# Row-maximum units of an attention dealt unevenly over its key steps, and two products and a sum issued together every four key steps

## The chip, the core and the metric

The kernel runs on one core of a Trainium2 chip. The time is the device time of one execution in microseconds (us); smaller is better. Five engines work side by side, each through its own list of instructions in order, and wait for one another by semaphores: TensorE (PE; its weight loads, PEld, overlap its matmuls), VectorE (DVE), ScalarE (ACT), GpSimd (POOL) and SyncE (SP, which issues the DMAs).

## The reference

Two layers on x of 2 x 2048 x 512. The first is a running mean with a feed-forward part; the second, where the change lies, is a transformer block with a relative position bias:

```
qh = q.reshape(Bb, n, N_HEADS, hd)
kh = k.reshape(Bb, n, N_HEADS, hd)
vh = v.reshape(Bb, n, N_HEADS, hd)
scores = jnp.einsum('bqhd,bkhd->bhqk', qh, kh) / np.float32(np.sqrt(hd))
bias = rel_table[_rel_bucket(n)]
scores = scores + jnp.transpose(bias, (2, 0, 1))[None]
attn = jax.nn.softmax(scores, axis=-1)
ctxv = jnp.einsum('bhqk,bkhd->bqhd', attn, vh).reshape(Bb, n, hid)
```

with 2 batches, 16 heads of 32 and n = 2048.

## The kernel before

The program is a row of stages with barriers between them. The change is in `attention`, which works through 16 head pairs n (`PAIRS`); the set of buffers is u = n mod 3. The scores of a pair are computed twice.

First, one or two pairs ahead, for the row maxima: 128 **units** e (`UNITS`). A unit is one matmul of 128 queries against 512 keys (`unit` on TensorE, L1109) and one reduction of the result over the keys on VectorE (`unit` there: L1231, or L1227 with the band added, where the bias is not constant). After the last unit of a pair, `maxima` turns the maxima into two rows that are laid into q by DMA, so that the second scores come out with the maximum subtracted.

Second, in **key steps** t = 0 to 63 (`STEP`): four blocks qc of 512 queries, 16 key tiles of 128 in each. A key step has two score matmuls, one a head (`scores`, L1115), for the 22 steps near the diagonal an add of the band on VectorE (`add_band`, L1252, 128 to 384 columns wide; `segment(t)` says which), and two exponentials on ScalarE (L1194) into a ring of eight steps. Over two key steps (a duo) there is a **product** with v (`product`, L1125: four matmuls of 32 output columns side by side, which the trace shows as two halves of four), and an add of the two steps on GpSimd (L1293); over four key steps (a quad) a **sum** of the exponentials (`total`, L1135, of the same form).

PSUM has eight banks: three for the scores in turn (`st`), three for the units (`s1`), one for the products and one for the sums. So the score matmul number i waits for the exponential of number i - 3, and unit e waits for the reduction of unit e - 3 (`RB = 3`).

The order is written out by hand on each engine. TensorE's, in a key step: score, unit, score, unit; after every odd step a product, after every second even step a sum. VectorE's: add, unit, add, unit. ScalarE copies the products and sums of a query block out (`take_products`, `take_sums`) two and three steps into the next. The units of pair 0, and 16 of pair 1, come ahead of the loop over pairs; from key step 56 on (`EARLY = 8`) the units are those of the pair after next.

Of the kernel before, what the change touches and what calls it, by code (L numbers as in the profile page):

```python
# [943 lines left out]
def attention(nc, g):  # L944
# [7 lines left out]
    with ctx:  # L952
# [6 lines left out]
        PAIRS = B * H1 // 2  # L959
        PB = H1 // 2  # L960
        SETS = 3
        NQC = S // CH
        STEP = NQC * QB
        UNITS = 2 * QB * NCH
        PER = UNITS // STEP
        EARLY = 8
        LOOPS = (PAIRS - 2) // SETS
        RB = 3
# [54 lines left out]
        def segment(t):  # L1023

            qc, kt = t // QB, t % QB
            lo, hi = max(kt - 1, 4 * qc), min(kt + 1, 4 * qc + 3)
            return (lo, hi) if lo <= hi else None
# [3 lines left out]
        for t in range(STEP):  # L1031
            ADDS.append(n_adds)
            n_adds += 2 if segment(t) else 0

        def units_of(n, u, t):

            ahead, at = (1, t + EARLY) if t < STEP - EARLY else (2, t + EARLY - STEP)
            if isinstance(n, int) and n + ahead >= PAIRS:
                return []
            return [(n + ahead, (u + ahead) % SETS, PER * at + i) for i in range(PER)]  # L1040

        TAKE_AT = {(c + 1) * QB + 2: c for c in range(NQC - 1)}

# [58 lines left out]
        @block.tensor  # L1102
        def _(pe):
            def unit(n, u, e):
                a, qt, kc = e // (QB * NCH), e // NCH % QB, e % NCH
                if e == 0:
                    pe.wait_ge(qk_in[u], (n // SETS) * 160 + 160 + START)
                pe.wait_ge(unit_max, n * UNITS + (e - RB + 1 + U0) + START)
                pe.matmul(s1(u, e), q[0:MROW, u, a, qt * P:(qt + 1) * P], k[0:MROW, u, a, kc * CH:(kc + 1) * CH],  # L1109
                          start=True, stop=True).then_inc(unit_mm, 1)  # L1110

            def scores(n, u, t, a):
                qc, kt = t // QB, t % QB
                pe.wait_ge(exp_done, n * (2 * STEP) + (2 * t + a - RB + 1 + E0) + START)
                pe.matmul(st(u, t, a), k[:, u, a, kt * P:(kt + 1) * P], q[:, u, a, qc * CH:(qc + 1) * CH],  # L1115
                          start=True, stop=True).then_inc(st_mm, 1)

            def product(n, u, d):
                qc, kd = d // QD, d % QD
                pe.wait_ge(exp_done, n * (2 * STEP) + (4 * d + 4 + E0) + START)  # L1120
                if kd == 0:
                    pe.wait_ge(av_taken, n * NQC + qc + START)
                for i in range(4):
                    t, a = 2 * d + i // 2, i % 2
                    mm = pe.matmul(av[HD * i:HD * i + HD, :], v[:, u, t % QB, HD * a:HD * a + HD],  # L1125
                                   pe_ring[:, t % RING, a, :], start=kd == 0, stop=kd == QD - 1)
                mm.then_inc(av_mm, 1)

            def total(n, f):
                qc, kf = f // QQ, f % QQ  # L1130
                pe.wait_ge(added, n * DUOS + (2 * f + 2 + A0) + START)
                if kf == 0:
                    pe.wait_ge(sum_taken, n * NQC + qc + START)
                for i in range(4):
                    mm = pe.matmul(sums[HD * i:HD * i + HD, :], ones[:, :], pp[:, (2 * f + i // 2) % ADDED, i % 2, :],  # L1135
                                   start=kf == 0, stop=kf == QQ - 1)
                mm.then_inc(sum_mm, 1)

            def pair(n, u):
                begun = not isinstance(n, int) or n > 0  # L1140
                pe.wait_ge(m_in, n * 128 + 128 + START)
                for t in range(STEP):
                    units = units_of(n, u, t)
                    for a in range(2):
                        scores(n, u, t, a)
                        if units:
                            unit(*units[a])
                    if t == 1 and begun:
                        product(n - 1, (u - 1) % SETS, DUOS - 1)
                    if t == 2 and begun:  # L1150
                        total(n - 1, QUADS - 1)
                    if t % 2 == 1 and t >= 3:
                        product(n, u, (t - 3) // 2)
                    if t % 4 == 2 and t >= 6:
                        total(n, (t - 6) // 4)

            pe.sem_inc(sum_mm, Q0)
            pe.sem_inc(av_mm, A0)
            pe.wait_ge(const_done, 9 + START)
            for e in range(UNITS):  # L1160
                unit(0, 0, e)
            for e in range(PER * EARLY):
                unit(1, 1, e)
            pair(0, 0)
            with pe.Fori(0, LOOPS) as i:
                for j in range(SETS):
                    pair(i * SETS + (j + 1), (j + 1) % SETS)
            for n in range(LOOPS * SETS + 1, PAIRS):
                pair(n, n % SETS)
            product(PAIRS - 1, (PAIRS - 1) % SETS, DUOS - 1)  # L1170
            total(PAIRS - 1, QUADS - 1)

        @block.scalar
        def _(act):
            def take_products(n, qc):
                act.wait_ge(av_mm, n * DUOS + ((qc + 1) * QD + A0) + START)
                act.wait_ge(cx_out[qc % 2], n * (32 * (NQC // 2)) + 32 * (qc // 2) + START)
                act.activation(cx[:, qc % 2, :], av, ACT.Copy).then_inc(av_taken, 1)  # L1178

            def take_sums(n, qc):  # L1180
                act.wait_ge(sum_mm, n * QUADS + ((qc + 1) * QQ + Q0) + START)
                act.wait_ge(sx_out[qc % 2], n * (64 * (NQC // 2)) + 64 * (qc // 2) + START)
                act.activation(sx[:, qc % 2, :], sums, ACT.Copy).then_inc(sum_taken, 1)

            def pair(n, u):
                for t in range(STEP):
                    for a in range(2):
                        act.wait_ge(st_mm, n * (2 * STEP) + (2 * t + a + 1) + START)
                        if segment(t):
                            act.wait_ge(band_added, n * n_adds + (ADDS[t] + a + 1) + START)  # L1190
                        if a == 0 and t % 2 == 0:
                            act.wait_ge(av_mm, n * DUOS + ((t - RING) // 2 + 1 + A0) + START)
                            act.wait_ge(added, n * DUOS + ((t - RING) // 2 + 1 + A0) + START)
                        act.activation(pe_ring[:, t % RING, a, :], st(u, t, a), ACT.Exp).then_inc(exp_done, 1)  # L1194
                    begun = not isinstance(n, int) or n > 0
                    if t == 2 and begun:
                        take_products(n - 1, NQC - 1)
                    if t == 3 and begun:
                        take_sums(n - 1, NQC - 1)
                    if t in TAKE_AT:  # L1200
                        take_products(n, TAKE_AT[t])
                    if t - 1 in TAKE_AT:
                        take_sums(n, TAKE_AT[t - 1])

            act.sem_inc(exp_done, E0)
            pair(0, 0)
            with act.Fori(0, LOOPS) as i:
                for j in range(SETS):
                    pair(i * SETS + (j + 1), (j + 1) % SETS)
            for n in range(LOOPS * SETS + 1, PAIRS):  # L1210
                pair(n, n % SETS)
            take_products(PAIRS - 1, NQC - 1)
            take_sums(PAIRS - 1, NQC - 1)

        @block.vector
        def _(dve):
# [30 lines left out]
            def add_band(n, u, t, a):  # L1247
                lo, hi = segment(t)
                qc, kt = t // QB, t % QB
                bank = st(u, t, a)[:, (lo - 4 * qc) * P:(hi + 1 - 4 * qc) * P]  # L1250
                dve.wait_ge(st_mm, n * (2 * STEP) + (2 * t + a + 1) + START)
                dve.tensor_tensor(bank, bank, wt[:, u, a, (lo - kt + 1) * P:(hi - kt + 2) * P],  # L1252
                                  ALU.add).then_inc(band_added, 1)

            def pair(n, u):
                for t in range(STEP):
                    units = units_of(n, u, t)
                    for a in range(2):
                        if segment(t):
                            add_band(n, u, t, a)  # L1260
                        if units:
                            unit(*units[a])
                    if units and units[-1][2] == UNITS - 1:
                        maxima(units[-1][0])

# [9 lines left out]
            for e in range(UNITS):  # L1275
                unit(0, 0, e)
            maxima(0)
            for e in range(PER * EARLY):
                unit(1, 1, e)
            with dve.Fori(0, LOOPS) as i:  # L1280
                for u in range(SETS):
# [675 lines left out]
```

## Time and profile before

| | |
|---|---|
| time, median of 3 | 4124.98 us (4122.06 to 4125.69) |
| profiled execution, time | 4120.69 us |
| its span, first to last instruction | 4118.9 us |
| TensorE matmuls busy | 3733.3 us, 91% |
| VectorE | 2366.2 us, 57% |
| ScalarE | 1540.5 us, 37% |
| GpSimd | 1978.2 us, 48% |
| mean granted clock of TensorE | 0.952 |

Busy time is the time in which at least one instruction of the engine runs. The granted clock is a share of 2.4 GHz: 1.00 is that level, 0.50 is 1.2 GHz. The attention stage takes the middle 1960 us or so of the span; the averages above mix it with other stages.

### The profile page before, as it was taken

Reading aid. Unit: us, or ns where it says so; the run is one execution under the profiler, and the core shown is the slowest. Engines: PE = TensorE matmul, PEld = TensorE weight load, DVE = VectorE, ACT = ScalarE, POOL = GpSimd, SP = SyncE. Lnnn points to the kernel's source line nnn. Section 1 sums busy time; section 2 is a strip of 40 time slices with the busy share of each in tenths; the row PEclk is TensorE's granted clock in tenths of the full one; section 3 lists DMA queues with packets and bytes.
Section 4 is the critical chain, followed back from the end, with each engine's and each line's share of the span. In section 5 each row is a group of like instructions: output and inputs, shape, how many; then the busy total and the mean of one; then the engine's idle time right before and its main releaser. Section 6 shows DMA issues by size and latency. Waiting matters only on the chain. (4 is left out here: it accounts for less than half of the span.)

```text
span 4118.9 us, 62117 instructions
## 1 busy us (share of the span) xinstructions
PE 3733.3 (91%) x17724; PEld 2220.5 (54%) x17724; DVE 2366.2 (57%) x4632; ACT 1540.5 (37%) x2628; POOL 1978.2 (48%) x977
## 2 busy tenths in 40 slices
PE   6889999499699999999999999999996659999998
PEld 3677777377444444444434444444432448888887
DVE  3344534344498787777777777778851852222222
ACT  2111111122016565555656555656665111111111
POOL 1343443343216666565656666666665543333333
PEclk8899999799769999999999999999998889999999
DMA  6432231445620222211222212222001951000000
GB/s 228 130 113 70 70 108 46 147 169 196 181 61 12 58 58 61 58 39 28 60 58 58 61 23 45 60 58 58 12 9 58 317 179 42 31 31 31 31 31 31
DMA packets 178959, 320.84 MB, mean 78 GB/s; under 512 B 53795, under 2 KB 70339, under 8 KB 168775
## 3 DMA queue, kind: packets, MB, share of 16 engines
q1 hardware_dynamic: 170437, 311.39, 26.3%
q10 hardware_dynamic: 8256, 6.29, 0.6%
q8 instruction: 119, 1.95, 0.2%
q14 instruction: 147, 1.20, 0.1%
HBM read 219.44 MB, written 103.95 MB: 79 GB/s over the span
## 5 line engine op out<-in xcount | busy, mean ns | idle before, releaser
L1293 POOL TENSOR_TENSOR probs<-probs 128x1024 f32<-128x1024 f32 x512 | 1221.0, 2385 | 868.2 <-ACT probs L1194 868.2
L1194 ACT ACTIVATE probs<-ps 128x512 f32<-128x512 f32 x2048 | 1127.0, 598 | 768.6 <-PE ps L1115 473.2
L1231 DVE TENSOR_REDUCE mx<-ps 128x1 f32<-128x512 f32 x1344 | 886.4, 685 | 183.2 <-PE ps L1109 183.2
L1115 PE MATMUL ps<-q,k 128*128 128x512 f32 x2048 | 898.4, 444 | 39.1 <-ACT probs L1194 29.9
L1109 PE MATMUL ps<-k,q 126*128 126x512 f32 x2048 | 847.3, 427 | 52.2 <-DMA v<-v_d 32.0
L1115 PEld LDWEIGHTS ps<-q,k 128*128 128x128 f32 x2048 | 382.2, 188 | 811.3 <-ACT probs L1194 688.1
L1227 DVE CUSTOM_DVE_ANT_0 trash<-ps,wide 128x512 f32<-128x512 f32 x704 | 475.1, 687 | 157.5 <-PE ps L1109 130.1
L1125 PE MATMUL ps<-probs,v 128*32 128x512 f32 x4096 | 548.9, 608 | 7.3 <-ACT cx L1178 6.8
L1109 PEld LDWEIGHTS ps<-k,q 126*128 126x128 f32 x2048 | 403.8, 197 | 150.4 <-DVE mx L1227 47.6
L1801 POOL TENSOR_TENSOR u_lo<-u,u_hi 128x512 fp32r<-128x512 f32 x128 | 176.0, 1377 | 447.9 <-DVE u_hi L1751 447.9
L1252 DVE TENSOR_TENSOR ps<-ps,wt 128x256 f32<-128x256 f32 (+2 forms) x704 | 306.4, 439 | 138.3 <-PE ps L1115 136.8
L1751 DVE CAST u_hi<-u 128x512 fp32r<-128x512 f32 x128 | 55.7, 440 | 510.0 <-ACT u L1696 510.0
L1696 ACT ACTIVATE u<-ps,b 128x512 f32<-128x512 f32 x128 | 88.4, 690 | 530.4 <-PE ps L59 514.6
L1135 PE MATMUL ps<-probs,ones 128*32 128x512 f32 x2048 | 272.7, 605 | 1.4 <-POOL probs L1293 1.4
L57 PE MATMUL ps<-h_hi,w_hi 128*128 128x512 f32 x512 | 201.3, 393 | 5.4 <-POOL h_lo L1796 4.9
L57 PE MATMUL ps<-w_hi,u_hi 128*128 128x512 f32 x512 | 200.7, 392 | 2.9 <-POOL u_lo L1801 2.9
L59 PE MATMUL ps<-h_hi,w_lo 128*128 128x512 f32 x512 | 200.2, 391 | 0.0
L58 PE MATMUL ps<-h_lo,w_hi 128*128 128x512 f32 x512 | 200.2, 391 | 0.0
L59 PE MATMUL ps<-w_hi,u_lo 128*128 128x512 f32 x512 | 199.3, 389 | 0.0
L58 PE MATMUL ps<-w_lo,u_hi 128*128 128x512 f32 x512 | 199.2, 389 | 0.0
L654 POOL TENSOR_TENSOR a_lo<-attn,a_hi 128x512 fp32r<-128x512 f32 x64 | 82.3, 1291 | 225.1 <-ACT a_hi L548 225.0
L1125 PEld LDWEIGHTS ps<-probs,v 128*32 128x32 f32 x4096 | 80.8, 108 | 189.6 <-issue 100.4
(213 smaller groups left out, 4817.8 us busy)
## 6 DMA issues: line engine op xcount, KB each, us to landing
rb<-ratio_d SPq DMA_DIRECT2D x128, 128.0 KB, 4.4
q<-q_hi_d SPq DMA_DIRECT2D x32, 512.0 KB, 8.2
k<-k_hi_d SPq DMA_DIRECT2D x32, 512.0 KB, 10.7
ctx_t_d<-cx SPq DMA_DIRECT2D x128, 128.0 KB, 2.3
x<-x_d SPq DMA_DIRECT2D x16, 1024.0 KB, 5.6
xk<-in_x_t SPq DMA_DIRECT2D x8, 1024.0 KB, 11.4
xt<-in_x_chunks SPq DMA_DIRECT2D x8, 1024.0 KB, 7.9
y<-in_x_tiles SPq DMA_DIRECT2D x8, 1024.0 KB, 5.5
```

Source lines behind the costliest of these rows:

```text
L57: pe.matmul(out, w_hi, x_hi, start=start, stop=False)
L58: pe.matmul(out, w_hi, x_lo, start=False, stop=False)
L59: return pe.matmul(out, w_lo, x_hi, start=False, stop=stop)
L1109: pe.matmul(s1(u, e), q[0:MROW, u, a, qt * P:(qt + 1) * P], k[0:MROW, u, a, kc * CH:(kc + 1) * CH], start=True, stop=True).then_inc(unit_m ...
L1115: pe.matmul(st(u, t, a), k[:, u, a, kt * P:(kt + 1) * P], q[:, u, a, qc * CH:(qc + 1) * CH], start=True, stop=True).then_inc(st_mm, 1)
L1125: mm = pe.matmul(av[HD * i:HD * i + HD, :], v[:, u, t % QB, HD * a:HD * a + HD], pe_ring[:, t % RING, a, :], start=kd == 0, stop=kd == QD - 1)
L1135: mm = pe.matmul(sums[HD * i:HD * i + HD, :], ones[:, :], pp[:, (2 * f + i // 2) % ADDED, i % 2, :], start=kf == 0, stop=kf == QQ - 1)
L1194: act.activation(pe_ring[:, t % RING, a, :], st(u, t, a), ACT.Exp).then_inc(exp_done, 1)
L1227: dve.tensor_tensor_reduce(out=trash[:, e % 2, :], in0=s1(u, e), in1=wide[:, u, a, at:at + CH], scale=1.0, scalar=-3.0e38, op0=ALU.add, op ...
L1231: dve.tensor_reduce(out, s1(u, e), AX.X, ALU.max).then_inc(unit_max, 1)
L1252: dve.tensor_tensor(bank, bank, wt[:, u, a, (lo - kt + 1) * P:(hi - kt + 2) * P], ALU.add).then_inc(band_added, 1)
L1293: pool.tensor_tensor(pp[:, d % ADDED, :, :], pe_ring[:, 2 * d % RING, :, :], pe_ring[:, (2 * d + 1) % RING, :, :], ALU.add).then_inc(added, 1)
```

## The change

Three things, all in `attention`. The units are dealt by a table `COUNT`: one in each of the 22 key steps with a band, two or three in turn in the other 42 (2 each, and 22 of them a third), instead of two in every step; where a step has one unit it comes after both scores, where it has three the third comes after the second unit. Twelve units of pair 1 (`LATE`) instead of 16 come ahead of the loop. Products and sums are issued after steps t = 1, 5, 9 and so on, as two products (`finish`) and a sum in one row: those of quad j after step 4j + 5, the sum of the quad before it with them. And `take_sums` moves from three to six steps into the next query block.

```diff
+        COUNT = [1 if segment(t) else 2 for t in range(STEP)]
+        plain = [t for t in range(STEP) if not segment(t)]
+        extra = UNITS - sum(COUNT)
+        for i in range(extra):
+            COUNT[plain[i * len(plain) // extra]] += 1
+        LATE = sum(COUNT[STEP - EARLY:])
+        FIRST = [LATE + sum(COUNT[:t]) for t in range(STEP - EARLY)] + [sum(COUNT[STEP - EARLY:t]) for t in range(STEP - EARLY, STEP)]
...
-            return [(n + ahead, (u + ahead) % SETS, PER * at + i) for i in range(PER)]
+            return [(n + ahead, (u + ahead) % SETS, FIRST[t] + i) for i in range(COUNT[t])]
...
+            def finish(n, u, j):
+                product(n, u, 2 * j)
+                product(n, u, 2 * j + 1)
+
             def pair(n, u):
...
                     units = units_of(n, u, t)
-                    for a in range(2):
-                        scores(n, u, t, a)
-                        if units:
-                            unit(*units[a])
+                    between = min(max(len(units) - 1, 0), 1)
+                    scores(n, u, t, 0)
+                    for e in units[:between]:
+                        unit(*e)
+                    scores(n, u, t, 1)
+                    for e in units[between:]:
+                        unit(*e)
                     if t == 1 and begun:
-                        product(n - 1, (u - 1) % SETS, DUOS - 1)
-                    if t == 2 and begun:
-                        total(n - 1, QUADS - 1)
-                    if t % 2 == 1 and t >= 3:
-                        product(n, u, (t - 3) // 2)
-                    if t % 4 == 2 and t >= 6:
-                        total(n, (t - 6) // 4)
+                        finish(n - 1, (u - 1) % SETS, QUADS - 1)
+                        total(n - 1, QUADS - 2)
+                    if t % 4 == 1 and t >= 5:
+                        j = (t - 5) // 4
+                        finish(n, u, j)
+                        if j >= 1:
+                            total(n, j - 1)
+                        elif begun:
+                            total(n - 1, QUADS - 1)
```

VectorE's loop is changed like TensorE's. Two places show the order. First TensorE in plain key steps (no band) of the first pair. Before, from a product (probs,v) on; S is the row with q,k, a unit that with k,q:

```order
L1125 MATMUL ps<-probs,v 32x512 x4
L1115 MATMUL ps<-q,k 128x512
L1109 MATMUL ps<-k,q 128x512
L1115 MATMUL ps<-q,k 128x512
L1109 MATMUL ps<-k,q 128x512
L1135 MATMUL ps<-probs,ones 32x512 x4
L1115 MATMUL ps<-q,k 128x512
L1109 MATMUL ps<-k,q 128x512
L1115 MATMUL ps<-q,k 128x512
L1109 MATMUL ps<-k,q 128x512
L1125 MATMUL ps<-probs,v 32x512 x4
L1115 MATMUL ps<-q,k 128x512
```

Now, the last two key steps ahead of a block, and the block:

```order
L1122 MATMUL ps<-q,k 128x512
L1116 MATMUL ps<-k,q 128x512
L1122 MATMUL ps<-q,k 128x512
L1116 MATMUL ps<-k,q 128x512
L1122 MATMUL ps<-q,k 128x512
L1116 MATMUL ps<-k,q 128x512
L1122 MATMUL ps<-q,k 128x512
L1116 MATMUL ps<-k,q 128x512 x2
L1132 MATMUL ps<-probs,v 32x512 x8
L1142 MATMUL ps<-probs,ones 32x512 x4
L1122 MATMUL ps<-q,k 128x512
L1116 MATMUL ps<-k,q 128x512
```

The products and the sum stand behind one another now, and the step ahead of them has three units.

Second VectorE in key steps with a band. Before, one key step of two adds (ps,wt) and two units (the rows named ISA without tiles are waits and counts):

```order
L1252 TENSOR_TENSOR ps<-ps,wt 128x384
L1222 ISA
L1231 TENSOR_REDUCE mx<-ps 128x1
L1251 ISA
L1252 TENSOR_TENSOR ps<-ps,wt 128x384
L1222 ISA
L1231 TENSOR_REDUCE mx<-ps 128x1
```

Now, one such key step:

```order
L1269 TENSOR_TENSOR ps<-ps,wt 128x384
L1268 ISA
L1269 TENSOR_TENSOR ps<-ps,wt 128x384
L1239 ISA
L1248 TENSOR_REDUCE mx<-ps 128x1
```

Both adds stand ahead of the one unit.

## Rows read from the trace of the kernel before

**Rows 1.** Busy time of the attention stage, fifteen pairs, with the view's head line.
```profile
core 0: us, PE busy (x) PEld busy (x) DVE busy (x) ACT busy (x) POOL busy (x), PEclk, DMA share, GB/s
1203.00:3063.00 1860.00, 1802.20 (x9571) 765.54 (x9570) 1468.24 (x3285) 1115.69 (x2039) 1142.57 (x479) 1.00 0.22 48
```

**Rows 2.** Timeline of TensorE in plain steps: start, length, line, tiles, count [idle before].
```profile
2000.15 1.06 PE L1125 MATMUL ps<-probs,v 128*32 128x512 f32 x8
2001.15 0.50 PE L1115 MATMUL ps<-q,k 128*128 128x512 f32 x1
2001.49 0.39 PE L1109 MATMUL ps<-k,q 126*128 126x512 f32 x1
2001.72 0.39 PE L1115 MATMUL ps<-q,k 128*128 128x512 f32 x1
2001.95 0.39 PE L1109 MATMUL ps<-k,q 126*128 126x512 f32 x1
2002.27 1.07 PE L1135 MATMUL ps<-probs,ones 128*32 128x512 f32 x8
2003.27 0.50 PE L1115 MATMUL ps<-q,k 128*128 128x512 f32 x1
2003.61 0.40 PE L1109 MATMUL ps<-k,q 126*128 126x512 f32 x1
...
2005.75 0.39 PE L1109 MATMUL ps<-k,q 126*128 126x512 f32 x1
...
2007.64 1.06 PE L1125 MATMUL ps<-probs,v 128*32 128x512 f32 x8
```

**Rows 3.** Timeline of TensorE, only what runs at 2000.79: a product's second half.
```profile
2000.60 0.61 PE L1125 MATMUL ps<-probs,v 128*32 128x512 f32 x4
```

**Rows 4.** Timeline of VectorE in the same plain steps.
```profile
2004.05 1.29 DVE L1231 TENSOR_REDUCE mx<-ps 128x1 f32<-128x512 f32 x2 [0.56 <-PE ps L1109]
2006.46 0.69 DVE L1227 CUSTOM_DVE_ANT_0 trash<-ps,wide 128x512 f32<-128x512 f32 x1 [1.12 <-PE ps L1109]
...
2007.07 1.88 DVE L1231 TENSOR_REDUCE mx<-ps 128x1 f32<-128x512 f32 x3
```

**Rows 5.** Timeline of TensorE's weight loads in the same plain steps.
```profile
2006.80 0.19 PEld L1115 LDWEIGHTS ps<-q,k 128*128 128x128 f32 x1 [0.15 <-ACT probs L1194]
2007.21 0.19 PEld L1109 LDWEIGHTS ps<-k,q 126*128 126x128 f32 x1 [0.22 <-DVE mx L1227]
```

**Rows 6.** Timeline of VectorE in steps with a band.
```profile
2033.38 0.56 DVE L1252 TENSOR_TENSOR ps<-ps,wt 128x384 f32<-128x384 f32 x1
2033.85 0.68 DVE L1231 TENSOR_REDUCE mx<-ps 128x1 f32<-128x512 f32 x1
2034.45 0.42 DVE L1252 TENSOR_TENSOR ps<-ps,wt 128x256 f32<-128x256 f32 x1
2034.78 0.68 DVE L1227 CUSTOM_DVE_ANT_0 trash<-ps,wide 128x512 f32<-128x512 f32 x1
```

**Rows 7.** Timeline of ScalarE, in plain steps and in steps with a band.
```profile
2006.15 2.07 ACT L1194 ACTIVATE probs<-ps 128x512 f32<-128x512 f32 x4 [1.25 <-PE ps L1115]
...
2034.90 0.60 ACT L1194 ACTIVATE probs<-ps 128x512 f32<-128x512 f32 x1 [0.33 <-DVE ps L1252]
```

**Rows 8.** Timeline of VectorE around the maxima of a pair.
```profile
2057.49 0.69 DVE L1227 CUSTOM_DVE_ANT_0 trash<-ps,wide 128x512 f32<-128x512 f32 x1
...
2060.64 0.69 DVE L1227 CUSTOM_DVE_ANT_0 trash<-ps,wide 128x512 f32<-128x512 f32 x1 [0.31 <-issue]
```

**Rows 9.** Timeline of TensorE behind the maxima, and at its loop's branch.
```profile
2061.39 0.50 PE L1109 MATMUL ps<-k,q 126*128 126x512 f32 x1 [1.38 <-DVE mx L1227]
...
2077.58 0.49 PE L1115 MATMUL ps<-q,k 128*128 128x512 f32 x1 [2.60 <-issue]
```

**Rows 10.** Busy time and granted clock behind these two waits.
```profile
2061.40:2064.80 3.40, 3.40 (x21) 1.17 (x21) 2.67 (x6) 1.09 (x2) 2.04 (x1) 1.00 0.05 6
2078.90:2082.30 3.40, 3.40 (x12) 0.70 (x10) 3.40 (x9) 2.14 (x4) 0.00 (x0) 0.50 0.00 0
```

More of the change, by code:

```diff
@@ L964, in attention @@
         UNITS = 2 * QB * NCH
-        PER = UNITS // STEP
         EARLY = 8
@@ L1033, in attention @@
             n_adds += 2 if segment(t) else 0
+        COUNT = [1 if segment(t) else 2 for t in range(STEP)]
[5 more added lines that the diff above has]
+        FIRST = [LATE + sum(COUNT[:t]) for t in range(STEP - EARLY)] + [sum(COUNT[STEP - EARLY:t]) for t in range(STEP - EARLY, STEP)]
         def units_of(n, u, t):
-            ahead, at = (1, t + EARLY) if t < STEP - EARLY else (2, t + EARLY - STEP)
+            ahead = 1 if t < STEP - EARLY else 2
             if isinstance(n, int) and n + ahead >= PAIRS:
                 return []
-            return [(n + ahead, (u + ahead) % SETS, PER * at + i) for i in range(PER)]
+            return [(n + ahead, (u + ahead) % SETS, FIRST[t] + i) for i in range(COUNT[t])]
         TAKE_AT = {(c + 1) * QB + 2: c for c in range(NQC - 1)}
@@ L1161, in _ @@
                 unit(0, 0, e)
-            for e in range(PER * EARLY):
+            for e in range(LATE):
                 unit(1, 1, e)
@@ L1169, in _ @@
                 pair(n, n % SETS)
-            product(PAIRS - 1, (PAIRS - 1) % SETS, DUOS - 1)
+            finish(PAIRS - 1, (PAIRS - 1) % SETS, QUADS - 1)
+            total(PAIRS - 1, QUADS - 2)
             total(PAIRS - 1, QUADS - 1)
@@ L1197, in pair @@
                         take_products(n - 1, NQC - 1)
-                    if t == 3 and begun:
+                    if t == 6 and begun:
                         take_sums(n - 1, NQC - 1)
@@ L1201, in pair @@
                         take_products(n, TAKE_AT[t])
-                    if t - 1 in TAKE_AT:
-                        take_sums(n, TAKE_AT[t - 1])
+                    if t - 4 in TAKE_AT:
+                        take_sums(n, TAKE_AT[t - 4])
             act.sem_inc(exp_done, E0)
@@ L1257, in pair @@
                     units = units_of(n, u, t)
[L1258 to L1262, printed above, removed]
+                    between = min(max(len(units) - 1, 0), 1)
+                    if segment(t):
+                        add_band(n, u, t, 0)
+                    for e in units[:between]:
+                        unit(*e)
+                    if segment(t):
+                        add_band(n, u, t, 1)
+                    for e in units[between:]:
+                        unit(*e)
                     if units and units[-1][2] == UNITS - 1:
@@ L1277, in _ @@
             maxima(0)
-            for e in range(PER * EARLY):
+            for e in range(LATE):
                 unit(1, 1, e)
```

## The prediction

> **What bounds the kernel now.** I read the page first, then the busy time of stretches, then the timelines of a few microseconds on each engine, and the waits last. The table of stretches [rows 1] shows where the change lies: the loop over key steps begins at 1203 us, and in its first 1860 us, fifteen head pairs, TensorE is busy 1802 us, VectorE 1468, ScalarE 1116 and GpSimd 1143, at granted clock 1.00. One pair takes 1860 / 15 = 124.0 us, four key steps 7.75. TensorE sets the pace, but VectorE, at 79%, is not far behind.
>
> The timeline of TensorE [rows 2] gives the prices; I call a score matmul S (L1115), a unit's matmul U (L1109), a product P and a sum T. S and U that follow one another start 0.235 us apart. From the last U to a P or T: 0.32. From a P or T to the next S: 1.00, and from that S to its U 0.34, 0.11 more than usual, since the S's weights load unhidden. The halves of a product start 0.45 apart [rows 3], so its stream is 0.90 long. A lone P or T thus costs 0.90 of stream and 0.28 of entering and leaving (0.085 + 0.09 + 0.11).
>
> VectorE: a unit's reduction starts 0.44 after its matmul (2003.61 to 2004.05), and reductions in a row start 0.60 apart (three end 1.88 after the first starts, each 0.68 long) [rows 2, 4]. S and U have three PSUM banks each, so U number i cannot start before the reduction of number i-3 is through. The price of that shows at 2007.21: the reduction begun at 2006.46 frees the bank, the weight load starts 0.75 later, and the following P starts 0.43 after that load instead of 0.32 after the U [rows 2, 4, 5]. From the start of a reduction to the effective start of the U that needs its bank it is 0.75 + 0.11 = 0.86. Today this shows only in the step without P or T, where four units follow one another.
>
> **The change part by part.** *Fewer, longer blocks.* 48 lone blocks a pair become 16 of P, P, T. Their stream is unchanged; 32 times 0.28 = 9.0 us of entering and leaving go. The trace has no such triple block. Its length from first P to next S is at least 6 x 0.45 = 2.70 and at most 3 x 1.00 = 3.00; I take 6 x 0.45 + 0.09 = 2.80, since the second half of a product already follows the first without a pause. Last U to next effective S: 0.32 + 2.80 + 0.11 = 3.23 us.
>
> *What waits behind a block.* For those 3.2 us no S or U is issued. At most three units wait in PSUM, so VectorE runs dry after about 1.9 us and starts again only after the block. Before, it never had more than one 1.4 us block without new work.
>
> *Plain steps (42 of 64 in a pair) get 2 or 3 units: ten in four steps instead of eight.* Clock from the first S after a block: first U 0.24; its reduction 0.43 later (0.67); the others every 0.60, so the seventh at 4.27; the tenth U needs the seventh's bank: 4.27 + 0.86 = 5.13; plus 3.23 gives **8.36 us**. TensorE alone would need 7.2 (0.24 + 16 x 0.235 + 3.23). Before: 7.49, from the P of 2000.15 to the one of 2007.64 [rows 2]. About a third of the units are the longer kind with a band; when it is first after a block it starts 0.7 after its matmul (2005.75 to 2006.46) [rows 2, 4]: 0.12 a group on average.
>
> *Steps with a band (22 of 64) get 1 unit instead of 2.* VectorE's pitch falls from two adds and two units to two adds and one. The adds cost 0.47 (384 wide), 0.33 (256 wide), about 0.20 (128, by the same slope) [rows 6]. But S number 7 of a group needs the exponential of number 4, this needs its add, and that stands in VectorE's order behind four adds and two units. At the pair's boundary (widths 384, 256, 256, 384): adds at 0.43 and 0.90, unit 1.36, adds 1.96 and 2.29, unit 2.63, add 4 at 3.23; its exponential starts 0.46 after it, lasts 0.60, and frees the bank for S 0.16 later (0.05 as from the exponential of 2006.15, 0.60 long, to the load of 2006.80, and the 0.11 of a late load): 4.45 [rows 5 to 7]; the last U 0.24 after it, plus 3.23: 7.92 us. The fewer units save TensorE time that it then waits.
>
> *The sum over a pair.* Same reckoning for the sixteen groups between blocks: seven plain ones at 8.36 (58.5); one with eleven units, 8.96; the group with the maxima, where VectorE spends 3.15 instead of 0.61 between two units (2057.49 to 2060.64, [rows 8]), 2.54 more: 10.9; seven with band steps between 7.57 and 8.17, together 55.1. That is 133.5; band-kind units 1.1; loop branch of TensorE, 2.60 every third pair [rows 9], 0.9. Pair: **135.5 against 124.0, 11.5 more.** Fourteen pairs: +161. Pair 14 lacks units in its last groups: +10. Pair 15 has none, but ScalarE, at 0.49 an exponential (four in 2.07, [rows 7]), is starved in the same way: +8. Ahead of the loops four units fewer: -2.
>
> *The clock.* In the group of the maxima TensorE will stand still for some 2.4 us. Today the same wait is 1.38 us, and the clock stays 1.00 behind it; after 2.60 us at the loop's branch it is 0.50 for 3.4 us [rows 9, 10]. 2.4 is nearer to 2.60, so I take a loss of 1.7 us a pair, fifteen times: +25 (nothing, if it does not fall).
>
> Hidden: GpSimd's adds are 2.39 us each (1142.57 / 479, [rows 1]), two a group of 8; the later T frees its buffers at a block's end, which leaves it a whole group. Products finish two steps later, against a ring of eight steps. The copies of products and sums are only moved.
>
> Sum: 161 + 10 + 8 - 2 + 25 = 202 us on the profiled execution's 4120.7 us (4 us under the median shown, well within what the forecast can tell): **4323 us**.
>
> **Rivals.** *A, faster: TensorE keeps the pace.* Then only the 9.0 us a pair count: 16 x 9.0 = 144, 3977 us. For it: TensorE is the busiest engine and the switches are real. Against it: ten units would have to be taken within 3.8 us, 0.4 each against 0.60; it decides for this side if VectorE can work through the block, with five or six banks instead of three. The Trainium skill, page "TensorEngine Tiling (Array Packing)", Key Properties, says that changing the tiling mode drains TensorE; the 0.28 above agrees, and by that rule alone the result would be A.
>
> *B, no change:* the stalls only use up what the switches give back, 0.56 us a group of four steps on average: 4121 us. It needs the plain groups at about 7.8, for example if the last three units of a group fell after the block; the order printed puts them all ahead of it.
>
> *C, much slower: the clock falls in other groups too.* Price: 1.7 us in each of seven more groups of 14 pairs, +167: about 4490 us. Against it: by the reckoning above a pause there is about 0.4 us, and behind one of 1.38 the clock stayed at 1.00 [rows 9, 10]. The Trainium skill, "TensorE: Matmul & The Clock Gate", section on psum-queue depth-cycling, describes this: short idle spells between groups of matmuls, frequent enough, make the clock swing between its two levels. The rows seen so far do not bear it out.
>
> **How the numbers follow.** Forecast 0.83, A 0.07, B 0.04, C 0.06. Within the forecast: a block of 2.70 or 3.00 instead of 2.80 moves 250 groups by -25 or +50; the clock's fall is worth 25; the band groups, where several engines meet, 0.2 each or 20 in all. So 4240 to 4390 us, which leaves out A, B and C (0.17). Such runs tell 0.2%, about 8 us, from nothing: faster 0.07, same 0.04, slower 0.89.
>
> **What would show it.** A plain group of 8.4 us from block to block; a P, P, T block of 2.8 us to the next S; VectorE idle some 2 us around each block, and weight loads of U waiting for VectorE several times a group, where it now happens once; 10 to 11 us for the group of the maxima, with a granted clock of 0.50 behind it; band groups near 7.8. The forecast is wrong if VectorE's reductions run on through the blocks, if reductions come closer than 0.60 apart, or if the triple block is much shorter than its stream.

## The result

The changed kernel takes 4357.05 us (median of 4, 4352.88 to 4360.07) against 4123.52: the ratio is 1.0568, 95% interval 1.0549 to 1.0586. It is slower, as forecast (4323 us, 4240 to 4390). The profiled execution spans 4358.3 us, 239.4 more than before.

The busy time of stretches, fifteen pairs (columns as in [rows 1]):

```profile
1202.00:3288.00 2086.00, 1885.70 (x9556) 799.88 (x9556) 1451.98 (x3286) 1096.64 (x2038) 1142.93 (x479) 0.97 0.20 43
```

Against [rows 1] the stretch is 226 us longer and TensorE 84 us longer busy, while VectorE, ScalarE and GpSimd are as busy as before or less: for these three the added time is time in which they stand still. The granted clock is 0.97 where it was 1.00.

One plain group (four key steps without a band, ten units) with the triple block (two products and a sum) behind it, timeline of TensorE in the seventh pair (columns as in [rows 2]; the line numbers have moved: score L1122, unit L1116, product L1132, sum L1142):

```profile
2102.45 0.50 PE L1122 MATMUL ps<-q,k 128*128 128x512 f32 x1
2102.79 0.40 PE L1116 MATMUL ps<-k,q 126*128 126x512 f32 x1
...
2107.58 0.51 PE L1116 MATMUL ps<-k,q 126*128 126x512 f32 x1
2108.02 1.92 PE L1132 MATMUL ps<-probs,v 128*32 128x512 f32 x16
2109.76 1.04 PE L1142 MATMUL ps<-probs,ones 128*32 128x512 f32 x8
2110.73 0.50 PE L1122 MATMUL ps<-q,k 128*128 128x512 f32 x1
```

From first score to first score it is 8.28 us; the units reach from 2102.79 to 2107.58, 4.79 us for ten, and the block 2.71. VectorE in the same group, and its waits at TensorE's weight loads:

```profile
2103.22 1.29 DVE L1248 TENSOR_REDUCE mx<-ps 128x1 f32<-128x512 f32 x2 [2.51 <-PE ps L1116]
...
2105.64 1.88 DVE L1248 TENSOR_REDUCE mx<-ps 128x1 f32<-128x512 f32 x3
...
2108.05 1.29 DVE L1248 TENSOR_REDUCE mx<-ps 128x1 f32<-128x512 f32 x2
2111.50 0.69 DVE L1248 TENSOR_REDUCE mx<-ps 128x1 f32<-128x512 f32 x1 [2.17 <-PE ps L1116]
```

```profile
2105.78 0.19 PEld L1116 LDWEIGHTS ps<-k,q 126*128 126x128 f32 x1 [0.31 <-DVE mx L1244]
2106.38 0.19 PEld L1116 LDWEIGHTS ps<-k,q 126*128 126x128 f32 x1 [0.42 <-DVE mx L1248]
2106.98 0.19 PEld L1116 LDWEIGHTS ps<-k,q 126*128 126x128 f32 x1 [0.30 <-DVE mx L1248]
2107.58 0.19 PEld L1116 LDWEIGHTS ps<-k,q 126*128 126x128 f32 x1 [0.30 <-DVE mx L1248]
```

VectorE ends 1.3 us into the block and begins again 0.8 us behind it: 2.2 to 2.5 us idle a group. In between, the loads of the units come 0.60 apart and each waits for VectorE. [Rows 5] showed one such wait in a group of eight units; here there are seven, four of them shown.

The length of VectorE's idle time is not what changed in the plain groups: before, too, it was 2.2 us a group on average, in pieces [rows 4]. Now it lies in one piece around the block, and the two more units come on top of it. In the steps with a band it did grow: in key steps 22 to 25, which have five units now instead of eight, from 0.0 to 2.6 us a group over pairs 0 to 13.

The group of the maxima, VectorE and then TensorE, and the busy time and clock behind it:

```profile
2164.43 0.68 DVE L1244 CUSTOM_DVE_ANT_0 trash<-ps,wide 128x512 f32<-128x512 f32 x1
...
2167.30 0.69 DVE L1244 CUSTOM_DVE_ANT_0 trash<-ps,wide 128x512 f32<-128x512 f32 x1 [0.31 <-issue]
```

```profile
2168.05 1.40 PE L1116 MATMUL ps<-k,q 126*128 126x512 f32 x2 [2.13 <-DVE mx L1244]
2169.38 3.64 PE L1132 MATMUL ps<-probs,v 128*32 128x512 f32 x16
2172.79 1.92 PE L1142 MATMUL ps<-probs,ones 128*32 128x512 f32 x8
```

```profile
1382.70:1386.10 3.40, 3.33 (x14) 1.10 (x18) 2.05 (x5) 1.70 (x4) 1.64 (x1) 0.50 0.17 39
2167.80:2174.60 6.80, 6.55 (x26) 1.57 (x26) 2.66 (x7) 0.00 (x0) 0.00 (x0) 0.50 0.04 5
2231.80:2235.20 3.40, 3.07 (x21) 1.18 (x25) 2.85 (x7) 2.46 (x5) 2.38 (x1) 1.00 0.32 71
```

The pause of [rows 9] grew from 1.38 to 2.13 us, and here the clock is at 0.50 behind it (second row), so that two products last 3.64 instead of 1.92 us. The first and the third row of the clock belong to key steps 18 to 21 of two other pairs. TensorE pauses 1.31 us in both, and the clock is at 0.50 behind the one and at 1.00 behind the other:

```profile
1381.45 0.50 PE L1122 MATMUL ps<-q,k 128*128 128x512 f32 x1 [1.31 <-ACT probs L1211]
...
2231.65 0.50 PE L1122 MATMUL ps<-q,k 128*128 128x512 f32 x1 [1.31 <-ACT probs L1211]
```

From the start times of the scores, mean us of a group over pairs 0 to 13. The forecast is that of the prediction; its 0.12 is the addition for units of the longer kind:

| group | before | forecast | after |
|---|---|---|---|
| seven plain ones, ten units | 7.35 | 8.36 + 0.12 | 8.35 |
| eleven units | 7.48 | 8.96 + 0.12 | 9.05 |
| with the maxima | 8.93 | 10.9 + 0.12, with the clock 12.7 | 12.30 |
| key steps 18 to 21 | 7.75 | 8.17 at most | 9.53 |
| 62 to 1, the pair's boundary | 9.29 | 7.92 + 0.9 | 10.24 |
| five other band groups, sum | 39.4 | 39.0 at least | 40.2 |
| a pair | 124.3 | 137.2 | 139.8 |

Added up from a pair's first score to the next pair's first score, pairs 0 to 13 take 215.5 us more (15.4 each), pair 14 11.2 and pair 15, up to the end of its last sum, 12.7 (115.4 against 102.7). What lies ahead of the loop is 1.6 shorter, what lies behind it 1.5 longer. Together 239.

### The profile page after: what moved, and what is told of

Same layout as the page of the kernel before. It is cut to its first block and busy times, and to the rows that moved or that the text cites. A ratio compares the mean times of both kernels' runs of the same rounds, so it can differ in the third digit from the quotient of the medians.

```text
span 4358.3 us, 62117 instructions
## 1 busy us (share of the span) xinstructions
PE 3829.5 (88%) x17724; PEld 2263.7 (52%) x17724; DVE 2349.4 (54%) x4632; ACT 1519.8 (35%) x2628; POOL 1978.6 (45%) x977
## 5 line engine op out<-in xcount | busy, mean ns | idle before, releaser
L1248 DVE TENSOR_REDUCE mx<-ps 128x1 f32<-128x512 f32 x1344 | 867.1, 685 | 319.9 <-PE ps L1116 319.8
L1122 PE MATMUL ps<-q,k 128*128 128x512 f32 x2048 | 867.3, 434 | 160.7 <-ACT probs L1211 148.7
L1116 PE MATMUL ps<-k,q 126*128 126x512 f32 x2048 | 927.1, 476 | 83.9 <-DVE mx L1244 32.4
L1122 PEld LDWEIGHTS ps<-q,k 128*128 128x128 f32 x2048 | 382.7, 190 | 580.7 <-ACT probs L1211 324.8
L1116 PEld LDWEIGHTS ps<-k,q 126*128 126x128 f32 x2048 | 402.9, 197 | 444.0 <-DVE mx L1248 227.9
L1132 PE MATMUL ps<-probs,v 128*32 128x512 f32 x4096 | 532.5, 641 | 0.2 <-ACT probs L1211 0.2
L1269 DVE TENSOR_TENSOR ps<-ps,wt 128x256 f32<-128x256 f32 (+2 forms) x704 | 291.9, 440 | 273.4 <-PE ps L1122 260.2
L1142 PE MATMUL ps<-probs,ones 128*32 128x512 f32 x2048 | 270.8, 601 | 0.5 <-POOL probs L1314 0.5
L1132 PEld LDWEIGHTS ps<-probs,v 128*32 128x32 f32 x4096 | 111.9, 114 | 252.8 <-issue 163.6
```

The source lines that it names most:

```text
L1248: dve.tensor_reduce(out, s1(u, e), AX.X, ALU.max).then_inc(unit_max, 1)
```

## The experiments

Each theory's numbers stand as they were put down before the run. Ratios are to the kernel before on the same chip.

**1. The blocks alone.** `COUNT` is 2 in every step; the rest as changed.

```diff
-        COUNT = [1 if segment(t) else 2 for t in range(STEP)]
+        COUNT = [2 for t in range(STEP)]
...
```

> One part of the change alone: products and sum in one block every four key steps, but two units in every key step as before. My theory (VectorE has at most three units in PSUM when a block begins, runs dry behind it, and then sets the pace at 0.60 us a unit): plain groups of four steps have eight units, the eighth waits for the fifth's reduction, 0.24 + 0.43 + 4 x 0.60 + 0.86 + 3.23 = 7.2 us, a little under before (7.3 to 7.5); in steps with a band VectorE has two adds and two units a step to make up after each block, about 1 us more a group than before (7.8 to 8.8); the maxima group about 9.7 and more where the clock falls. Together +5 to +7 us a pair: 4200 to 4240 us. Rival 1 (the uneven deal is what costs, the blocks are free or a gain): 3980 to 4100 us. Rival 2 (the blocks cost all of it, the deal nothing): 4340 us or more, with plain groups above 8 us.

Measured: 4246.5 us, 1.0321 (1.0303 to 1.0338). TensorE in a plain group:

```profile
2048.83 0.50 PE L1120 MATMUL ps<-q,k 128*128 128x512 f32 x1
...
2053.03 0.50 PE L1114 MATMUL ps<-k,q 126*128 126x512 f32 x1
2053.47 1.92 PE L1130 MATMUL ps<-probs,v 128*32 128x512 f32 x16
...
2056.18 0.50 PE L1120 MATMUL ps<-q,k 128*128 128x512 f32 x1
```

7.35 us here; the mean of the seven plain groups is 7.17, 0.18 under before, as forecast. The band groups (without the boundary) are 8.73 against 7.86, the maxima's 11.4. Key steps 22 to 25 of the eighth pair show why the band groups grow, before and then in this run (columns as in [rows 1]):

```profile
2119.92:2127.77 7.85, 7.60 (x45) 3.11 (x41) 7.85 (x20) 5.24 (x10) 4.77 (x2) 1.00 0.00 0
2174.32:2183.42 9.10, 7.98 (x45) 3.23 (x41) 6.89 (x16) 4.95 (x9) 4.75 (x2) 1.00 0.07 16
```

Before, VectorE was busy in all of the 7.85 us, so here it had no idle time in which a block could hide; now it stands still for 2.2 of 9.10 us. The total is 6 us above the range: the maxima's group had been put at 9.7 us and more, and the boundary came to 10.7 against 9.3. Both rivals fall: the blocks cost, but by the band steps and the maxima, and they are not all of it.

**2. The deal alone.** `COUNT` as changed; products, sums and `take_sums` where they were before.

```diff
-                        finish(n - 1, (u - 1) % SETS, QUADS - 1)
-                        total(n - 1, QUADS - 2)
-                    if t % 4 == 1 and t >= 5:
...
+                        product(n - 1, (u - 1) % SETS, DUOS - 1)
+                    if t == 2 and begun:
+                        total(n - 1, QUADS - 1)
+                    if t % 2 == 1 and t >= 3:
+                        product(n, u, (t - 3) // 2)
+                    if t % 4 == 2 and t >= 6:
+                        total(n, (t - 6) // 4)
```

> The other part alone: units dealt 1 / 2 / 3 as in the change, but products and sums issued one by one where they were before. My theory: with blocks of 1.4 us VectorE is fed again before it has run dry for long; plain groups of ten units about 8.0 us (TensorE's own work 7.8, the last unit waits 0.2 for VectorE), 0.6 over before; band groups about 7.1, 0.7 under before; the maxima group 1 us longer. Together +2 to +3 us a pair: 4145 to 4175 us. Rival 1 (the deal is what costs): 4300 us or more. Rival 2 (the deal relieves VectorE in the band steps and gains): 4060 us or less.

Measured: 4187.19 us, 1.0169 (1.0152 to 1.0186). A plain group, ten units:

```profile
2026.90 0.50 PE L1122 MATMUL ps<-q,k 128*128 128x512 f32 x1
...
2033.92 1.06 PE L1132 MATMUL ps<-probs,v 128*32 128x512 f32 x8
2034.92 0.50 PE L1122 MATMUL ps<-q,k 128*128 128x512 f32 x1
```

8.02 us; the mean is 8.11 (forecast 8.0). The band groups gain only 0.33 (7.53 against 7.86; forecast 0.7), and the total is 12 us above the range. So blocks alone give +3.2%, the deal alone +1.7%, both +5.7%. In plain groups it is -0.18, +0.76 and +1.00: the two do not add up there; the remaining 0.42 is what ten units and the long block cost only together. In the band groups the deal takes back half of what the blocks do (+0.87, -0.33, together +0.43).

**3. The sum ahead of the products in the block.**

```diff
...
-                        finish(n, u, j)
                         if j >= 1:
                             total(n, j - 1)
                         elif begun:
                             total(n - 1, QUADS - 1)
+                        finish(n, u, j)
```

> The whole change, but in each block the sum is issued ahead of the two products, so that GpSimd's buffers come free about 1.9 us earlier. After the change GpSimd waits 754 us in all for sums. My theory: that wait is hidden behind a ring of eight steps, so 4357 us within 0.3%. Rival (GpSimd's late adds hold back the exponentials and so the scores): at least 1 us a group shorter, 16 x 15 groups, 4100 to 4200 us.

Measured: 4355.46 us, 1.0581 (1.0563 to 1.0599). GpSimd's wait for the sums, in the list of waits of the changed kernel and then of this run (us in total, times, longest):

```profile
POOL probs L1314 <- PE ps L1142: 754.5, 254, 8.1
```

```profile
POOL probs L1314 <- PE ps L1142: 286.2, 183, 5.5
```

468 us of waiting go and the time stays, as the theory had it: GpSimd's waiting was hidden.

**4. Even deal, the sum right behind a product.** The kernel before, the sum one key step later.

```diff
-                    if t == 2 and begun:
+                    if t == 3 and begun:
                         total(n - 1, QUADS - 1)
...
-                    if t % 4 == 2 and t >= 6:
-                        total(n, (t - 6) // 4)
+                    if t % 4 == 3 and t >= 7:
+                        total(n, (t - 7) // 4)
...
```

> The kernel before, even deal, lone products, with one move: the sum is issued one key step later, right behind a product, so that 48 blocks a pair become 32 (16 of product and sum, 16 of a product), each with four units and four scores or less between them. My theory: 16 switches of 0.28 us fall away, 4.5 us a pair in all; where TensorE sets the pace (nine groups of sixteen) that is 0.28 a group, and a block of 2.2 us is short enough that three units in PSUM cover it; where VectorE sets the pace (band steps) nothing. 2.5 to 4.5 us a pair: 4055 to 4085 us. Rival (any longer block starves VectorE): 4150 us or more. Second rival (switches cost nothing really): 4124 us within 0.2%.

Measured: 4104.75 us, 0.9968 (0.9957 to 0.9979), a small gain, 20 us above the range put down. The plain groups came to 6.99 to 7.28, but three band groups grew, those whose key step 3, 23 or 43 now has the pair of product and sum (9.34, 8.35 and 8.28 against 8.16, 7.85 and 7.80). The "nothing" put down for the band steps was wrong: already a block of two costs there.

**5. Two banks for the scores, four for the units.** The whole change, PSUM shared out otherwise.

```diff
-        RB = 3
+        RB, UB = 2, 4
...
-        s1 = lambda u, e: ps[:, RB + (u * UNITS + e) % RB, :]
+        s1 = lambda u, e: ps[:, RB + (u * UNITS + e) % UB, :]
...
-                pe.wait_ge(unit_max, n * UNITS + (e - RB + 1 + U0) + START)
+                pe.wait_ge(unit_max, n * UNITS + (e - UB + 1 + U0) + START)
...
```

> The whole change, with PSUM's banks shared out otherwise: two for the scores and four for the units instead of three and three. My theory (the tenth unit of a plain group waits for the reduction of the one that holds its bank): it now waits for the sixth's, one pitch of 0.60 earlier, so plain groups 7.8 us instead of 8.4; in band steps a score now waits for the exponential before the last, 1 us more a group; all in all 4340 to 4400 us. Rival (the plain groups are long because of the triple block itself or the clock, not because of the units' banks): plain groups stay at 8.3 us or more.

Measured: 4515.26 us, 1.0962 (1.0938 to 1.0985). A plain group:

```profile
2152.60 0.50 PE L1122 MATMUL ps<-q,k 128*128 128x512 f32 x1
...
2157.70 1.92 PE L1132 MATMUL ps<-probs,v 128*32 128x512 f32 x16
...
2160.41 0.50 PE L1122 MATMUL ps<-q,k 128*128 128x512 f32 x1
```

7.81 us, with the same block of 2.71: against the 8.28 of the same four steps above, the fourth bank takes 0.5 of the forecast 0.6 off; the plain groups of pair 14 are 7.80 too, over pairs 0 to 13 the mean is 8.02. So the number of the units' banks sets the plain group's length, and that although the scores have one bank fewer. The total is 115 us above the range: the band groups (9.3 to 11.3 us) are 1.9 us longer than in the change where 1 us was put down, and the granted clock of the stage's fifteen pairs is 0.92.

**6. TensorE kept busy in its pauses.** The whole change, with matmuls added whose results are overwritten by the true ones.

```diff
...
+                    if t == 20 and units:
+                        idle_unit(*units[0], 5)
                     scores(n, u, t, 1)
...
+                        if t == 57 and i == 0:
+                            idle_scores(n, u, t + 1, 0, 9)
                         unit(*e)
```

> The whole change, and in TensorE's two longest pauses a row of matmuls that nobody reads: nine repeats of the next score (key step 57, ahead of the units that wait for the maxima) and five of the step's own unit (key step 20, where a score waits for an add). My theory (the granted clock falls to 0.50 behind these pauses and the block that follows runs at half speed): clock 1.00 behind both, the group of the maxima about 11 instead of 12.3 us, that of steps 18 to 21 about 8.3 instead of 9.5; 25 to 45 us less than the change: 4310 to 4335 us. Rival (the low clock costs nothing, as the engine waits in any case): 4357 us or more.

Measured: 4324.28 us, 1.0506 (1.0489 to 1.0524). The change has 1.0568, so this run is 0.6%, some 26 us, under it. The pause of the maxima, filled by nine matmuls (first row), and the busy time and clock behind it:

```profile
2141.87 2.22 PE L1136 MATMUL ps<-q,k 128*128 128x512 f32 x9
2144.19 1.10 PE L1116 MATMUL ps<-k,q 126*128 126x512 f32 x2
2145.21 1.92 PE L1146 MATMUL ps<-probs,v 128*32 128x512 f32 x16
```

```profile
2144.20:2151.00 6.80, 6.12 (x35) 2.51 (x36) 4.64 (x11) 1.86 (x4) 2.38 (x1) 1.00 0.04 5
```

The unit behind it comes as late, 2.55 us after the score ahead of it (2.53 in the change), but the products last 1.92 instead of 3.64 us. The maxima's group is 10.78 (12.30), that of steps 18 to 21 8.62 (9.53): 14 x 2.43 = 34 of the 47 us by which the two profiled executions differ. The low clock behind these pauses is on the path, and the rival falls.

**7. The sum behind a product in plain steps only.**

```diff
...
-                    if t % 4 == 2 and t >= 6:
-                        total(n, (t - 6) // 4)
+                    f = t // 4 - 1
+                    if t % 4 == (2 if segment(4 * f + 7) else 3):
+                        if f >= 0:
+                            total(n, f)
+                        elif begun:
+                            total(n - 1, QUADS - 1)
...
```

> The kernel before with the sum behind a product, but only where the key step has no band; in band steps the sum stays where it was before. Theory: plain groups at 7.0 us as in the run with the sum behind the product everywhere, band groups as before (7.8 instead of the 8.3 to 9.2 of that run): 3 to 4 us a pair less than before, 4060 to 4085 us. Rival (the longer band groups there only moved waits of VectorE that come up elsewhere): 4100 us or more.

Measured: 4079.46 us, 0.9909 (0.9892 to 0.9926): 0.9% under the kernel before, the fastest of all versions here and within the range put down. Half a plain group with the pair of product and sum:

```profile
1982.60 0.50 PE L1115 MATMUL ps<-q,k 128*128 128x512 f32 x1
...
1984.83 1.06 PE L1125 MATMUL ps<-probs,v 128*32 128x512 f32 x8
1985.71 1.04 PE L1135 MATMUL ps<-probs,ones 128*32 128x512 f32 x8
1986.68 0.50 PE L1115 MATMUL ps<-q,k 128*128 128x512 f32 x1
```

Four units, then a block of 1.85 us. The eight plain groups are 6.99 to 7.28 (before 7.32 to 7.48), 0.23 less on average; the band groups are as before. The maxima's group is 7.96 (8.93), a third of the gain of 2.9 us a pair; what shortens it was not tried.

**8. The same, with eight units moved out of the widest band steps.**

```diff
+        wide_steps = [t for t in range(STEP) if segment(t) and segment(t)[1] - segment(t)[0] == 2]
+        plain = [t for t in range(STEP - EARLY) if t % 4 == 0 and not segment(t)]
+        COUNT = [2 - (t in wide_steps) + (t in plain[:len(wide_steps)]) for t in range(STEP)]
...
```

> The run with the sum behind a product in plain steps, and eight units of a pair dealt elsewhere: one instead of two in the eight steps whose band is 384 wide, three instead of two in eight plain steps that follow a lone product or precede it by two steps. Theory: VectorE sets the pace in the wide band steps, so 0.6 us goes for each unit moved; a plain group of nine units costs TensorE 0.24 and a wait of up to 0.2: 1 to 3 us a pair less, 4025 to 4055 us. Rival (any uneven deal costs more in plain steps than it gives): above the run without it.

Measured: 4125.96 us, 1.0016 (1.0007 to 1.0026), 46.5 us above run 7: the rival holds. TensorE between two blocks with five units instead of four:

```profile
1970.66 0.50 PE L1120 MATMUL ps<-q,k 128*128 128x512 f32 x1
...
1972.92 0.49 PE L1114 MATMUL ps<-k,q 126*128 126x512 f32 x1
1973.35 1.06 PE L1130 MATMUL ps<-probs,v 128*32 128x512 f32 x8
```

2.69 us to the block where run 7 has 2.23. A unit moved in costs 0.59 on average (0.17 to 0.90 in its group). The band groups gave back 1.8 us a pair instead of 4.8. Three of the seven gave nothing, key steps 18 to 21, 38 to 41 and 58 to 61: there VectorE had 1.3 to 1.5 us idle a group in the kernel before, so what it has to do in all does not set their length. Of the groups at 2, 22 and 42, where it had 0.4 us idle or none, each gave back 0.4 to 0.7 us.

## Why the prediction came out as it did

In the plain steps and at the maxima the mechanism was right. *What waits behind a block* and *plain steps*: VectorE idle 2.2 to 2.5 us around each block, units 0.60 apart, 8.35 us a group where 8.36 (8.48 with the band kind) was worked out. Runs 1, 2 and 5 change the number of units, the length of the block and the number of banks one by one, and the plain group follows each (7.17, 8.11 and, in the same four steps, 7.81 us). *Fewer, longer blocks*: the triple block is 2.71 us, near the lower bound of 2.70, not 2.80. The switches saved are real, but gain only where the units between two blocks fit the three banks: run 7 has one switch fewer in a plain group, priced at 0.28, and is 0.23 us shorter there. Rival A thus had its effect and not its condition. The Trainium skill, page "TensorEngine Tiling (Array Packing)", Key Properties, says that a change of tiling mode drains TensorE; run 7 fits that, with the 0.23 us of one switch. The switches were the smaller of two effects here.

That the total came so near is in part luck, as terms were off both ways. The plain groups and the maxima's came out 1.3 us a pair under the forecast; some of that is the addition of 0.12 a group for the longer kind of unit, which by the prediction's own numbers (0.7 less 0.43, for a third of the units) is 0.09. Four terms were put too low.

*The clock* was put at the maxima alone, 1.7 us a pair, and held for unlikely elsewhere, because a pause of 1.38 us in [rows 9] had left it at 1.00 and the pauses of other groups were put at about 0.4 us. The maxima's part was 1.5 (run 6). The step that missed is the pause elsewhere: in key steps 18 to 21 it is 1.31 us, and these steps lost another 0.9 behind it, in nine of the first fifteen pairs and not in the others. Step 18 has three units, which VectorE takes ahead of the first add, and a block lies just ahead of it. Neither alone gives the long group: it is 8.24 us in run 1 and 7.76 in run 2, against 9.53. To that extent rival C came true. The section on psum-queue depth-cycling in the Trainium skill, "TensorE: Matmul & The Clock Gate", tells of short idle spells between groups of matmuls, frequent enough that the clock swings between its two levels. The rows above agree, with 0.50 behind a pause of 1.31 us at 1382.70. Run 5, whose band groups are longer still, has a granted clock of 0.92; its pauses were not looked at one by one.

*The loop's branch* was priced at TensorE's 0.9 a pair. VectorE stands still too, every third pair, where its own loop branches, ahead of the last four adds of the boundary group:

```profile
1619.78 0.76 DVE L1269 TENSOR_TENSOR ps<-ps,wt 128x256 f32<-128x256 f32 x2 [2.29 <-issue]
```

```profile
1621.09 0.50 PE L1122 MATMUL ps<-q,k 128*128 128x512 f32 x1 [2.97 <-ACT probs L1211]
```

VectorE stands 2.29 us, and TensorE waits 2.97 for the exponential behind it. The boundary group came to 10.24 instead of 8.8. Six of the fourteen have one branch or the other in them and took 11.9 to 13.3 us; the other eight took 7.9 to 8.1, near the 7.92 worked out, but for two of 9.6 and 9.7. The kernel before showed it already: 9.4 to 11.8 against 8.0 to 8.3.

*Pair 15*, without units, lost 12.7 us instead of 8. The granted clock there is 0.97. In run 6, which adds nothing to this pair, it is 1.00 and the pair takes 112.5 us instead of 115.4: by these two executions about 2.9 us are the low clock; 9.8 remain where 8 was put.

*The five other band groups* came to 40.2 us where at least 39.0 was put.

## What to carry to other kernels

Before joining work of one engine into longer blocks, count how much the engines behind it can have in store when a block begins: here three banks, 1.9 us of reductions, against a block of 3.2 us. What a saved switch is worth is read from TensorE's rows, what the block takes away from the idle time of the engine it feeds, for each kind of step by itself: an average of 79% busy hid groups in which VectorE had no idle time at all. The larger of the two decides; a block of two in the plain steps was the point where the first was larger. A deal that evens out an engine's busy time over steps gains only where that engine's total, and not a chain of waits, sets the step's length.

## What the runs showed of the hardware

After a pause of TensorE of 1.31 us the granted clock fell to 0.50 in some pairs (1382.70) and stayed at 1.00 in others (2231.80) of the same execution; in the kernel before it stayed after 1.38 us. After the pause of 2.1 us at the maxima it fell in twelve of the first fourteen pairs of the change, and not in the other two (2.14 and 1.79 us). So the length of the one pause alone does not tell it; what else does stays open. With these pauses filled by matmuls whose results are not used, it stayed at 1.00 behind both in every pair (run 6).
